# Two propagation passes of a graph network: a fifth of the destination blocks summed from gathered rows instead of adjacency blocks

## The chip, the cores and the metric

The kernel runs on one core of a Trainium2 chip. The metric is the device time of one execution in microseconds (us): the median of three runs. The engines are named as in the profile: PE is TensorE (its matmuls) and PEld its weight loads, DVE is VectorE, ACT is ScalarE, POOL is GpSimd, and SP is SyncE, which only issues transfers. All transfers run on 16 DMA engines that the issuing queues share.

## The reference

A graph of N = 6250 nodes with 128 features and E = 106,250 directed edges (`src`, `dst`, sorted by `dst`; 50,000 random edges in both directions and a loop on each node) goes through four layers, each followed by a residual and a layer norm. The change touches the second layer alone:

```python
norm_out = jnp.clip(out_deg, 1.0, None) ** (-0.5)
norm_in = jnp.clip(in_deg, 1.0, None) ** (-0.5)
h0 = h
x = h
for _ in range(3):
    msg = (x * norm_out[:, None])[src]
    agg = jax.ops.segment_sum(msg, dst, num_segments=N)
    x = 0.5 * (agg * norm_in[:, None]) + 0.5 * h0
return x @ W.T
```

The layers around it are an edge-feature layer with a small network (layer 0), an attention over the edges (8 heads, gathered keys and values), and a last layer that sums neighbours and applies two matrices.

## The kernel before

The nodes lie in NW = 49 windows of P = 128. A window has at most 18 x 128 = 2304 incoming edges (K = 18); where that does not hold, another branch of the program runs (`any_case`), which the profiled execution does not enter.

**Layer 0** goes through the windows in a loop. Beside its own work it counts the edges of each window into blocks of an adjacency matrix: VectorE makes 16-bit one-hots (lines 1100 and 1106), TensorE multiplies them (line 1626, weights taken as every second element of a tile), ScalarE copies the counts to `abuf`, and SP stores them in DRAM as `adj`: for each window 49 blocks of 128 x 128 counts in bf16 side by side, 1568 KB (line 534). At the end of a window VectorE writes the scaled node row z in two f16 halves, a high and a low part, to `zp[0]`: 256 columns per node (lines 1039 and 1042).

**The three passes** (`propagate`, line 1645) multiply with this adjacency. For each destination window TensorE runs 49 matmuls, one for each source window: weights `aslot[:, slot, s, :]` (128x128 bf16), moving `z[:, s, :]` (128x256 f16), summed in one of two halves of the PSUM tile `acc` (line 1654). SP loads the 1568 KB of a destination window into one of three slots of `aslot` (line 542), each load waiting until the window three before has been multiplied. VectorE reads the sum, scales it, adds half of the layer's input and writes the next z row into the other `zp` (lines 1177, 1178, 1181, 1039, 1042): five operations per window, each waiting for the one before. A pass starts when the 49 z rows of the pass before are there (`s_z`). The third pass carries the end of the layer: two transposes and two products per window on TensorE, layer norm, queries to `Q`, and keys and values through `store` to the DRAM table `kv_tab`, which GpSimd writes.

Passes 0 and 1 run the same code with no pieces in it. TensorE's, VectorE's and SP's code for a pass is a loop over groups of 6 windows (`windows`, `skewed`), so a window's instructions are fetched as part of a loop body.

**Attention** follows: per window GpSimd gathers 18 x 128 rows of 1 KB from `kv_tab` (line 672), one indirect DMA for each 128 edges; its code for TensorE, VectorE and ScalarE is written out for all 49 windows. ScalarE and GpSimd have nothing to do in passes 0 and 1.

The order on each queue is the order of the code; there is no planner. Semaphores that matter here: `s_z` counts z rows, `s_fagg` finished windows of a pass (it starts at 3), `s_facc` windows whose sum VectorE has read (it starts at 2), `s_a` the landed adjacency loads.

Of the kernel before, what the change touches and what calls it, by code (L numbers as in the profile page):

```python
# [35 lines left out]
D2 = 2 * D  # L36
# [9 lines left out]
L1_STEPS = 3  # L46
# [142 lines left out]
    return min(CHUNK_W, NW - CHUNK_W * g)  # L189


ROWS = max(2 * K * D2, 3 * NW * P // 2, 2 * K * D + WB * (P + BW) // 2)


def build(nc, A, out):
    ctx = ExitStack()
    with ctx:
# [12 lines left out]
        edge_tab = dram("edge_tab", (ER, 2, ROW), I32)  # L210
        off_tab = dram("off_tab", (NB + 1,), I32)
        adj = dram("adj", (NW, P, NW, P), BF16)
        drow_tab = dram("drow_tab", (NW, CHUNK), F16)


# [52 lines left out]
        aslot, at = carve(r_rows, 0, (3, NW, P), BF16)  # L268
        assert at <= ROWS

        rows = r_rows[:, 0:2 * K * D2].rearrange("p (b n) -> p b n", b=2)
        oh = r_oh[:, :].rearrange("p (b k n) -> p b k n", b=2, n=P)
        piece, at = carve(r_oh, K * P, (2, CHUNK_W, CHUNK_W, P), BF16)
# [56 lines left out]
        dloc, _ = carve(r_dst, 0, (NW, K))  # L330
        idx_cur = sb("idx_cur", [P, 2, K], I32)
        store = sb("store", [P, 2, D2])
        dloc16, _ = carve(store[:, :, :].rearrange("p b n -> p (b n)"), 0, (NW * K + 1,), F16)
        dloc16 = dloc16[:, 0:NW * K].rearrange("p (w k) -> p w k", k=K)
        iota_f = sb("iota_f", [P, P])
        gamma = sb("gamma", [P, 2])
        beta = sb("beta", [P, 2])
# [99 lines left out]
        s_store = sem("rows_to_store"); s_stored = sem("rows_stored"); s_free = sem("store_buffer_free")  # L437


        s_ap = [sem(f"piece_loaded{i}") for i in range(2)]; s_psum = sem("piece_summed"); s_pacc = sem("piece_accumulated")  # L440
        s_tl = [sem(f"tail_piece_loaded{i}") for i in range(TRING)]; s_tsum = sem("tail_summed"); s_tacc = sem("tail_accumulated")
        s_relu = sem("tail_relu_ready"); s_tout = sem("tail_product_ready"); s_tx = sem("tail_step"); s_tvar = sem("tail_variances_ready")
# [54 lines left out]
        def _(sp):  # L497
# [30 lines left out]
            def usual_case():  # L528
                sp.wait_ge(s_dloc, 1)
                sp.dma_start(drow_tab.rearrange("w (p k) -> p w k", p=P), dloc16[:, :, :]).then_inc(s_drowst, 16)  # L530

                def store_adjacency(w, G):
                    sp.wait_ge(s_evac, (w.v + 1) * (WB // EV) + CREDIT)
                    sp.dma_start(adj[bass.ds(w.v, 1), :, :, :].rearrange("a p w n -> p (a w n)"),
                                 abuf[:, w.mod(2), :, :].rearrange("p w n -> p (w n)")).then_inc(s_ab, 16)
                    sp.wait_ge(s_ab, (w.v + 1) * 16)
                    sp.sem_inc(s_abf, 1)
                windows(sp, 0, store_adjacency)

                def load_adjacency(w, G):  # L540
                    sp.wait_ge(s_fagg, G.v + 1)
                    sp.dma_start(aslot[:, G.mod(3), :, :].rearrange("p w n -> p (w n)"),
                                 adj[bass.ds(w.v, 1), :, :, :].rearrange("a p w n -> p (a w n)")).then_inc(s_a[G.mod(3)], 16)
                sp.wait_ge(s_edge, NW + CREDIT)
                for phase in range(L1_STEPS):
                    windows(sp, phase, load_adjacency, 6)

                def load_dst_row(w):
                    sp.wait_ge(s_ohT, w.v + 1)
                    sp.dma_start(drow[:, w.mod(2), :],  # L550
                                 drow_tab[bass.ds(w.v, 1), :].to_broadcast([P, CHUNK])).then_inc(s_drow[w.mod(2)], 16)

                def load_piece(c, g):
                    n = W(c.i, DG * c.rest + g, DG * c.unroll)
                    k = group_windows(g)
                    sp.wait_ge(s_psum, c.v * (DG + 1) + (g + 2 if g >= 2 else g + 1))
                    sp.dma_start(piece[:, n.mod(2), 0:k, :, :].rearrange("p w s n -> p w (s n)"),
                                 adj[CHUNK_W * g:CHUNK_W * g + k, :, bass.ds(c.v * CHUNK_W, CHUNK_W), :]
                                 .rearrange("w p s n -> p w (s n)")).then_inc(s_ap[n.mod(2)], 16)

                def load_attention(w, e, c, j, ahead):
                    if ahead == 2:
                        load_dst_row(w.plus(2))
                    if c is not None:
                        for g in PARTS_OF[j]:
                            if g < DG:
                                load_piece(c, g)
                sp.wait_ge(s_drowst, 16)
                load_dst_row(W(0, 0, 0))
                load_dst_row(W(0, 1, 0))  # L570
                attention(sp, load_attention)
                for g in range(DG):
                    k = group_windows(g)
                    if g == 0:
                        sp.wait_ge(s_agg, NW - 1 + CREDIT)
                    if g == 3:
                        sp.wait_ge(s_agg, NW + CREDIT)
                    if g >= TRING:
                        sp.wait_ge(s_tsum, g - TRING + 1)
                    sp.dma_start(tpiece[g % TRING][:, 0:k, :, :].rearrange("p w s n -> p w (s n)"),  # L580
                                 adj[CHUNK_W * g:CHUNK_W * g + k, :, NW - TAIL:NW, :]
                                 .rearrange("w p s n -> p w (s n)")).then_inc(s_tl[g % TRING], 16)
                for g in range(DG):
                    k = group_windows(g)
                    sp.wait_ge(s_norm, min(CHUNK_W * (g + 1), NW))
                    if k == CHUNK_W:
                        sp.dma_start(out[CHUNK_W * g * P:CHUNK_W * (g + 1) * P, :].rearrange("(w p) d -> p w d", p=P),
                                     X[:, CHUNK_W * g:CHUNK_W * (g + 1), :]).then_inc(s_outst, 16)
# [29 lines left out]
        def _(pool):  # L618
# [42 lines left out]
                windows(pool, phase, store_window)  # L661

            def usual_case():
                store_rows(0, kv_tab)

                def gather_window(w, G):
                    pool.wait_ge(s_idx, w.v + 1)
                    pool.wait_ge(s_agg, w.v + 1)
                    pool.sem_inc(s_spare, 1)
                    for g, (a, b) in enumerate(TILES8):  # L670
                        for k in range(a, b):
                            pool.indirect_dma_start(rows[:, w.mod(2), k * D2:(k + 1) * D2], None, kv_tab,  # L672
                                                    bass.IndirectOffsetOnAxis(ap=idx_cur[:, w.mod(2), k:k + 1], axis=0)
                                                    ).then_inc(s_gat[w.mod(2)][g], 16)
                windows(pool, 0, gather_window)
# [33 lines left out]
        def _(act):  # L709
# [144 lines left out]
            def usual_case():  # L854
                load_edges(W(0, 0, 0))
                skewed_twice(act, l0, lambda: copy_tables(1))
                windows(act, 0, l1_last)
                w0 = W(0, 0, 0)
                act.wait_ge(s_mm, MM2)
                copy(iota_ps, iota_f[:, :]).then_inc(s_iota, 1)  # L860
                indices(w0)
                indices(w0.plus(1))
                transposed_onehot(w0)
                attention(act, l2)
                tail()
# [32 lines left out]
        def _(dve):  # L898
# [252 lines left out]
            def l1_end(w, link, stores):  # L1151
# [12 lines left out]
                V.tensor_tensor(store[:, (stores * NW + w.rest) % 2, :], psA[:, D:3 * D], bqkv[:, D:3 * D], ALU.add).then_inc(s_store, 1)  # L1164
                dve.wait_ge(s_store, w.v + stores * NW + 1)

            def l1_steps(s0):
                for step in range(L1_STEPS):
                    last = step == L1_STEPS - 1
                    n1 = 6 if last else 3  # L1170
# [2 lines left out]
                    def l1(w, G, link=link, last=last, step=step):  # L1173
# [11 lines left out]
                            return  # L1185
                        l1_end(w, link, 0)
                        link.end()
                    windows(dve, step, l1, 6)
                    s0 += n1 * NW
                return s0  # L1190

# [332 lines left out]
        def _(pe):  # L1524
# [117 lines left out]
                l0_turn(None, w)  # L1642


            def propagate(phase, z, width, pieces):

                def step(w, e):
                    if w is not None:
                        G = w.plus(phase * NW)
                        pe.wait_ge(s_facc, G.v + 1)  # L1650
                        pe.wait_ge(s_a[G.mod(3)], (G.div(3) + 1) * 16)
                    for s in range(NW):
                        if w is not None:
                            m = mm(acc[:, G.mod(2), 0:width], aslot[:, G.mod(3), s, :], z[:, s, :],  # L1654
                                   start=(s == 0), stop=(s == NW - 1))
                        if e is not None and s in pieces:
                            pieces[s](e)
                    if w is not None:
                        m.then_inc(s_fagg, 1)
# [128 lines left out]
            def usual_case():  # L1788
# [9 lines left out]
                l0(W(0, NW - 1, 0), W(0, NW - 2, 0), W(0, NW - 3, 0))  # L1798
                l0(None, W(0, NW - 1, 0), W(0, NW - 2, 0))
                l0(None, None, W(0, NW - 1, 0))  # L1800
                propagate(0, zp[0], D2, {})
                propagate(1, zp[1], D2, {})
                propagate(2, zp[0], D2, {14: l1_turn, 18: l1_out, 37: l1_turn_x, 41: l1_qkv})
                expand(W(0, 0, 0), 0)
                expand(W(0, 0, 0), 1)
# [90 lines left out]
```

## Time and profile before

| | |
|---|---|
| time, median of three runs | 2981.99 us (2981.02 to 2982.19) |
| the profiled execution's own time | 2985.34 us |
| its span, first to last instruction | 2983.7 us |
| granted TensorE clock, mean over the span | 0.977 |
| PE busy | 2466.1 us (83%) |
| DVE busy | 1945.7 us (65%) |
| ACT busy | 1021.2 us (34%) |
| POOL busy | 975.9 us (33%) |
| DMA, mean over the span | 206 GB/s |

The kernel's time is that of the program's execution; the span leaves out 1.6 us around it. Stages of the span, by the trace: setup to about 240 us, layer 0 to 882, pass 0 from 882.4 to 1148.7, pass 1 to 1413, pass 2 to 1765, attention to about 2900, and the last layer's tail to 2983.7. The shares of busy time are averages over these stages; the clock is given in parts of full speed, 2.4 GHz.

### The profile page before, as it was taken

How to read it: one execution, taken by the hardware profiler on the slowest of the kernel's cores; microseconds unless marked ns; L12 is line 12 of the kernel's file. 1: busy time of each engine (PE TensorE's matmuls, PEld its weight loads, DVE VectorE, ACT ScalarE, POOL GpSimd, SP SyncE). 2: the span in 40 equal slices, each digit the busy share in tenths (PEclk: the TensorE clock that was granted, in tenths of full speed). 3: DMA queues.
4: the chain of work that ended last, by engine and by line, in shares of the span. 5: the costliest groups of instructions: out<-in, count | busy, mean ns of one | idle time of the engine just before them, and what ended most of it. 6: DMA issues, size and time to landing. Idle time of an engine off the chain costs nothing.

```text
span 2983.7 us, 53656 instructions
## 1 busy us (share of the span) xinstructions
PE 2466.1 (83%) x19142; PEld 1967.4 (66%) x19142; DVE 1945.7 (65%) x3852; ACT 1021.2 (34%) x1659; POOL 975.9 (33%) x1006
## 2 busy tenths in 40 slices
PE   7786777777779999999999975677777778777887
PEld 6675666666668888888777754555555555555554
DVE  8896999999963333332444445677777777777775
ACT  0004666666650000000111113445444444544444
POOL 1381000000000000000000017777777777777750
PEclk9999999999999999999999986799999999999998
DMA  3116555555568888888666644566666666666654
GB/s 83 9 23 154 222 224 223 215 216 214 215 238 300 300 299 292 301 300 301 234 240 246 234 163 130 163 199 197 207 202 201 194 203 205 200 200 209 200 180 120
DMA packets 215063, 615.69 MB, mean 206 GB/s; under 512 B 56445, under 2 KB 147287, under 8 KB 183601
## 3 DMA queue, kind: packets, MB, share of 16 engines
q1 hardware_dynamic: 161424, 432.82, 42.6%
q0 software_dynamic: 46480, 123.70, 13.6%
q10 hardware_dynamic: 7056, 57.81, 5.5%
q8 instruction: 65, 1.06, 0.1%
q14 instruction: 38, 0.30, 0.0%
HBM read 525.69 MB, written 89.38 MB: 206 GB/s over the span
## 4 chain that ended last, share of the span: by engine, by line
PE 51%; ACT 19%; DVE 13%; issue 8%; ACTq 3%; POOL 3%; DMA 3%; DVEq 1%; SPq 0%; POOLq 0%
PE acc L1654 23%; PE pair L1688 7%; ACT r_l L804 6%; DVE sc L1216 4%; PE acc L1606 4%; ACT r_zq L748 4%; PE pair L1705 3%; PE psA L1544 3%; ACT r_l L806 3%; POOL r_rows L672 3%; DVE r_rows L1214 2%; ACTq L731 2%; PE pair L1626 1%; PE psA L1677 1%; PE pair L1724 1%
## 5 line engine op out<-in xcount | busy, mean ns | idle before, releaser
L672 POOL DMA_INDIRECT r_rows<-kv_tab,idx_cur x882 | 835.4, 947 | 274.4 <-issue 272.6
L1654 PE MATMUL acc<-r_zq,r_rows 128*128 128x256 f16 x7203 | 820.3, 273 | 7.0 <-DVE r_zq L1042 3.7
L1654 PEld LDWEIGHTS acc<-r_zq,r_rows 128*128 128x128 bf16 x7203 | 711.1, 99 | 104.7 <-issue 10.8
L658 POOL DMA_DIRECT2D kv_tab<-store x49 | 26.5, 542 | 1508.8 <-DVE store L1164 1445.4
L1688 PE MATMUL pair<-r_zq,r_l 128*128 128x128 f32 x1764 | 239.7, 291 | 158.8 <-DVE r_rows L1214 88.2
L1705 PE MATMUL pair<-r_oh,r_w 128*128 128x512 bf16 (+1 forms) x1716 | 363.6, 367 | 0.0
L748 ACT CAST r_zq<-pair 128x784 bf16<-128x784 f32 x392 | 305.6, 836 | 165.3 <-PE pair L1626 164.7
L1688 PEld LDWEIGHTS pair<-r_zq,r_l 128*128 128x128 f32 x1764 | 216.9, 198 | 192.2 <-DVE r_rows L1214 108.3
L1762 PE MATMUL acc<-r_rows,r_oh 128*128 128x136 f32 x1764 | 227.3, 290 | 87.2 <-DVE r_rows L1228 87.2
L1762 PEld LDWEIGHTS acc<-r_rows,r_oh 128*128 128x128 f32 x1764 | 218.9, 198 | 108.7 <-issue 108.7
L1626 PE MATMUL pair<-r_rows 128*128 128x196 bf16 x1568 | 188.8, 252 | 105.8 <-ACT r_zq L748 62.6
L1705 PEld LDWEIGHTS pair<-r_oh,r_w 128*128 128x128 bf16 x1716 | 163.5, 98 | 169.7
L1177 DVE TENSOR_SCALAR yb<-acc,nin 128x128 f32<-128x128 f32 x147 | 51.5, 350 | 340.6 <-PE acc L1654 326.9
L792 ACT COPY xT<-psB 128x128 f32<-128x128 f32 x49 | 13.0, 265 | 724.3 <-PE psB L1665 724.3
L1626 PEld LDWEIGHTS pair<-r_rows 128*128 128x128 bf16 x1568 | 129.2, 98 | 151.3 <-ACT r_zq L748 78.8
L1606 PE MATMUL acc<-r_oh,r_rows 128*128 128x128 f32 x1764 | 218.0, 279 | 11.7 <-DMA r_rows<-in_edge_attr 11.7
L804 ACT ACTIVATE r_l<-r_tab,minus_p 128x2304 f32<-128x2304 f16 x49 | 219.8, 4485 | 0.0
L1606 PEld LDWEIGHTS acc<-r_oh,r_rows 128*128 128x128 f32 x1764 | 207.5, 194 | 12.1 <-issue 12.1
L1214 DVE TENSOR_TENSOR r_rows<-r_rows,pair 128x512 f32<-128x512 f32 (+1 forms) x245 | 146.4, 629 | 70.4 <-PE pair L1688 42.3
L1106 DVE TENSOR_TENSOR r_rows<-r_tab 128x1568 bf16<-128x1568 bf16 x196 | 188.4, 961 | 0.0
L818 ACT ACTIVATE acc<-sc 128x144 f32<-128x144 f32 x49 | 14.4, 294 | 506.0 <-DVE sc L1219 506.0
L1544 PE MATMUL psA<-r_rows 125*128 125x49 bf16 x1700 | 163.1, 269 | 29.6 <-DVE r_rows L922 29.3
(222 smaller groups left out, 3136.9 us busy)
## 6 DMA issues: line engine op xcount, KB each, us to landing
r_rows<-adj SPq DMA_DIRECT2D x147, 1568.0 KB, 7.1
adj<-r_zq SPq DMA_DIRECT2D x49, 1568.0 KB, 5.3
r_oh<-adj SPq DMA_DIRECT2D x132, 512.0 KB, 4.4
r_rows<-in_edge_attr ACTq DMA_DIRECT2D x49, 1152.0 KB, 5.7
r_tab<-drow_tab SPq DMA_DIRECT2D x49, 576.0 KB, 4.3
r_rows<-kv_tab,idx_cur POOLq DMA_INDIRECT x882, 3.1
r_rows<-adj SPq DMA_DIRECT2D x12, 640.0 KB, 4.7
kv_tab<-store POOLq DMA_DIRECT2D x49, 128.0 KB, 6.1
```

The source lines that it names most:

```text
L672: pool.indirect_dma_start(rows[:, w.mod(2), k * D2:(k + 1) * D2], None, kv_tab, bass.IndirectOffsetOnAxis(ap=idx_cur[:, w.mod(2), k:k + 1] ...
L748: copy(v, c.rearrange("p b (w n) -> p b w n", n=BN)).then_inc(s_evac, 1)
L804: nc.scalar.activation(ohT[:, :, :], drow[:, w.mod(2), :].rearrange("p (e k) -> p k e", k=K), ACT.Abs, bias=minus_p[:, :]).then_inc(s_dist, 1)
L1106: V.tensor_tensor(coh[:, q * QB // 2:(q + 1) * QB // 2, :, :], comb_t[:, bass.ds(at, QB)].rearrange("p (b t) -> p b t", t=2).unsqueeze(2). ...
L1214: V.tensor_tensor(kv[:, a:b, 0:D], kv[:, a:b, 0:D], qe, ALU.mult).then_inc(s_prod, 1)
L1544: m = mm(psA[:, at:at + NW], hlo[0:EP, par, :, j], hhi[0:EP, par, :, j], start=(first and j == 0), stop=(last and j == HJ - 1), skip_group ...
L1606: m = mm(acc[:, w.mod(2), 0:P], ea[:, w.mod(2), k, :], oh[:, w.mod(2), k, :], start=(k == 0), stop=(k == K - 1))
L1626: m = mm(pair[(b // EV) % 2][:, b // 2 % 2, at:at + BW], loh[:, b // 2, :, b % 2], coh[:, b // 2, :, b % 2], start=True, stop=True)
L1654: m = mm(acc[:, G.mod(2), 0:width], aslot[:, G.mod(3), s, :], z[:, s, :], start=(s == 0), stop=(s == NW - 1))
L1688: m = mm(pair[0][:, (w.mod(2) + g) % 2, at:at + D], ohT[:, k, :], at_window(Q, w), start=True, stop=True)
L1705: m = mm(pair[1][:, g % 2, 0:k * P].rearrange("p (w n) -> p w n", n=P), part, piece[:, n.mod(2), 0:k, s, :], start=(s == 0 and i == 0), st ...
L1762: m = mm(acc[:, 0, 0:D + H], oh[:, 0, k, :], r, start=(k == 0), stop=(k == K - 1))
```

## The change

Nine of the 49 destination windows (6, 11, ..., 46) are summed in passes 0 and 1 from their edges instead of from the adjacency. For this each z row is also written to DRAM (`z_tab[0]` by GpSimd during layer 0, `z_tab[1]` by ScalarE's queue during pass 0). GpSimd gathers, for each of the 18 groups of 128 edges of such a window, the z rows of their sources (128 rows of 512 B) into one of two buffers in `r_oh`; VectorE compares the edges' destinations, which are kept in a tile of their own, with 0..127 into an f16 one-hot (128 x 2304) in `r_l0`; and TensorE multiplies one-hot and rows, 18 matmuls of 128x256. The other 40 windows are multiplied as before. TensorE's, VectorE's and SP's code for the two passes is written out instead of looped; pass 2 keeps its code, with its slots counted on from the 80 dense windows.

```diff
+SPARSE = tuple(range(6, NW, 5))
+SPARSE_STEPS = 2
+GATHERED = [(t, w) for t in range(SPARSE_STEPS) for w in SPARSE]
+DENSE = [(t, w) for t in range(SPARSE_STEPS) for w in range(NW) if w not in SPARSE]
+def summed(t, w):
+    return t * NW + w + 1 + 3
...
+        z_tab = [dram(f"z_tab{t}", (NPAD, D2), F16) for t in range(SPARSE_STEPS)]
+        zrows, at = carve(r_oh, 0, (2, K, D2), F16)
+        oh16, at = carve(r_l0, 0, (2, K // 2, P, 2), F16)
...
-        dloc16, _ = carve(store[:, :, :].rearrange("p b n -> p (b n)"), 0, (NW * K + 1,), F16)
-        dloc16 = dloc16[:, 0:NW * K].rearrange("p (w k) -> p w k", k=K)
+        dloc16 = sb("dloc16", [P, NW, K], F16)
...
                 def load_adjacency(w, G):
+                    slot = w.plus(len(DENSE)).mod(3)
                     sp.wait_ge(s_fagg, G.v + 1)
...
-                for phase in range(L1_STEPS):
-                    windows(sp, phase, load_adjacency, 6)
+                for d, (t, w) in enumerate(DENSE):
+                    if d >= 3:
+                        sp.wait_ge(s_fagg, summed(*DENSE[d - 3]))
+                    sp.dma_start(aslot[:, d % 3, :, :].rearrange("p w n -> p (w n)"),
+                                 adj[w, :, :, :].rearrange("p w n -> p (w n)")).then_inc(s_a[d % 3], 16)
+                windows(sp, SPARSE_STEPS, load_adjacency, 6)
...
             def usual_case():                                  # GpSimd
+                def store_z(w, G):
+                    pool.wait_ge(s_z, w.v + 1)
+                    pool.sem_inc(s_spare, 1)
+                    pool.dma_start(z_tab[0][bass.ds(w.v * P, P), :], zp[0][:, bass.ds(w.v, 1), :].rearrange("p a d -> p (a d)")).then_inc(s_zst[0], 16)
+                windows(pool, 0, store_z)
+                for n, (t, w) in enumerate(GATHERED):
+                    if w == SPARSE[0]:
+                        pool.wait_ge(s_zst[t], 16 * NW)
+                    if n >= 2:
+                        pool.wait_ge(s_fagg, summed(*GATHERED[n - 2]))
+                    for k in range(K):
+                        pool.indirect_dma_start(zrows[:, n % 2, k, :], None, z_tab[t],
+                                                bass.IndirectOffsetOnAxis(ap=src_all[:, w, k:k + 1], axis=0)).then_inc(s_zg[n % 2], 16)
                 store_rows(0, kv_tab)
...
                 skewed_twice(act, l0, lambda: copy_tables(1))  # ScalarE
+                for w in range(NW):
+                    act.wait_ge(s_z, NW + w + 1)
+                    act.dma_start(z_tab[1][w * P:(w + 1) * P, :], zp[1][:, w, :]).then_inc(s_zst[1], 16)
...
+            def sparse_onehot(n):                              # VectorE
+                t, w = GATHERED[n]
+                if n >= 2:
+                    dve.wait_ge(s_fagg, summed(*GATHERED[n - 2]))
+                V.tensor_tensor(oh16[:, n % 2, :, :, :],
+                                dloc16[:, w, :].rearrange("p (k t) -> p k t", t=2).unsqueeze(2).to_broadcast([P, K // 2, P, 2]),
+                                rep_lo[:, :, :].unsqueeze(1).to_broadcast([P, K // 2, P, 2]), ALU.is_equal).then_inc(s_oh16, 1)
             def l1_steps(s0):
+                sparse_onehot(0)
+                sparse_onehot(1)
...
+                    if step < SPARSE_STEPS:
+                        for v in range(NW):
+                            l1(W(0, v, 0), W(0, step * NW + v, 0))
+                            if v in SPARSE:
+                                n = GATHERED.index((step, v)) + 2
+                                if n < len(GATHERED):
+                                    sparse_onehot(n)
+                    else:
+                        windows(dve, step, l1, 6)
...
+            def propagate_mixed(phase, z):                     # TensorE
+                pe.wait_ge(s_z, (phase + 1) * NW)
+                for w in range(NW):
+                    G = phase * NW + w
+                    pe.wait_ge(s_facc, G + 1)
+                    if w in SPARSE:
+                        n = GATHERED.index((phase, w))
+                        pe.wait_ge(s_oh16, n + 1)
+                        pe.wait_ge(s_zg[n % 2], (n // 2 + 1) * 16 * K)
+                        for k in range(K):
+                            m = mm(acc[:, G % 2, 0:D2], oh16[:, n % 2, k // 2, :, k % 2], zrows[:, n % 2, k, :], start=(k == 0), stop=(k == K - 1))
+                    else:
+                        d = DENSE.index((phase, w))
+                        pe.wait_ge(s_a[d % 3], (d // 3 + 1) * 16)
+                        for s in range(NW):
+                            m = mm(acc[:, G % 2, 0:D2], aslot[:, d % 3, s, :], z[:, s, :], start=(s == 0), stop=(s == NW - 1))
+                    m.then_inc(s_fagg, 1)
...
-                propagate(0, zp[0], D2, {})
-                propagate(1, zp[1], D2, {})
+                propagate_mixed(0, zp[0])
+                propagate_mixed(1, zp[1])
                 propagate(2, zp[0], D2, {14: l1_turn, 18: l1_out, 37: l1_turn_x, 41: l1_qkv})
```

## Rows read from the trace of the kernel before

**Rows 1.** Stages: stretch, length, busy us (x instructions) per engine, clock, DMA share, GB/s.
```profile
240.00:870.00 630.00, 491.13 (x3950) 407.12 (x3950) 560.54 (x1053) 425.47 (x922) 0.00 (x0) 0.99 0.56 213
882.40:1148.70 266.30, 264.46 (x2401) 235.89 (x2401) 79.94 (x245) 0.00 (x0) 0.00 (x0) 0.99 0.83 300
1148.70:1413.00 264.30, 262.37 (x2402) 234.95 (x2403) 79.94 (x246) 0.00 (x0) 0.00 (x0) 1.00 0.82 298
1765.50:2900.00 1134.50, 857.84 (x5544) 621.23 (x5545) 810.85 (x1408) 509.66 (x486) 836.44 (x884) 0.96 0.62 189
```
**Rows 2.** Lines, 882.4 to 1413: count, busy us, mean ns, idle before by releaser.
```profile
L1654 PE MATMUL acc<-r_zq,r_rows 128*128 128x256 f16 x4803 | 527.0, 273 | 7.0 <-DVE r_zq L1042 3.7 <-DMA r_rows<-adj 3.2
L1177 DVE TENSOR_SCALAR yb<-acc,nin 128x128 f32<-128x128 f32 x98 | 34.4, 351 | 321.2 <-PE acc L1654 321.2
```
**Rows 3.** Timeline of pass 0: start, duration, engine, line, operation, idle before.
```profile
881.46 0.35 DVE L1042 SCALAR_TENSOR_TENSOR r_zq<-X,nout,r_zq 128x128 f16<-128x128 f32 x1
...
890.28 0.35 DVE L1177 TENSOR_SCALAR yb<-acc,nin 128x128 f32<-128x128 f32 x1 [8.48 <-PE acc L1654]
...
917.02 0.35 DVE L1177 TENSOR_SCALAR yb<-acc,nin 128x128 f32<-128x128 f32 x1 [3.20 <-PE acc L1654]
...
1146.93 0.35 DVE L1177 TENSOR_SCALAR yb<-acc,nin 128x128 f32<-128x128 f32 x1 [3.09 <-PE acc L1654]
...
1148.35 0.35 DVE L1042 SCALAR_TENSOR_TENSOR r_zq<-xs,nout,r_zq 128x128 f16<-128x128 f32 x1
```
**Rows 4.** Timeline of layer 0: eight matmuls with every-second-element weights.
```profile
864.46 0.87 PE L1626 MATMUL pair<-r_rows 128*128 128x196 bf16 x8
```
**Rows 5.** Lines of VectorE by shape, layer 0 (first three) and attention (the last).
```profile
L1106 DVE TENSOR_TENSOR r_rows<-r_tab 128x1568 bf16<-128x1568 bf16 x176 | 169.2, 961 | 0.0
L1100 DVE TENSOR_TENSOR r_rows<-r_tab 128x1024 bf16<-128x1024 bf16 x176 | 120.2, 683 | 1.8
L1017 DVE TENSOR_TENSOR r_oh<-r_dst,iota_f 128x2304 f32<-128x2304 f32 x45 | 114.7, 2550 | 0.0
...
L1296 DVE TENSOR_TENSOR yb<-yb,X 128x128 f32<-128x128 f32 x47 | 13.7, 292 | 1.6
```
**Rows 6.** Gathers beside the histogram (timeline), and line 920's min/median/max ns over the kernel.
```profile
141.41 0.93 POOL L648 DMA_INDIRECT r_st<-edge_tab,row_i  x1 [0.30 <-issue]
...
145.01 2.97 POOL L648 DMA_INDIRECT r_st<-edge_tab,row_i  x1 [0.30 <-issue]
...
L920 DVE TENSOR_TENSOR r_rows<-r_oh,r_st x50: 2407/2424/2453, 15.4 to 203.0; 125x4352 bf16<-125x4352 bf16 x50
```
**Rows 7.** GpSimd's issues: busy, mean, idle before; then min/median/max ns, first and last start.
```profile
L672 POOL DMA_INDIRECT r_rows<-kv_tab,idx_cur x882 | 835.4, 947 | 274.4 <-issue 272.6
...
L672 POOL DMA_INDIRECT r_rows<-kv_tab,idx_cur x882: 940/946/1041, 1777.5 to 2883.7; - x177
...
L658 POOL DMA_DIRECT2D kv_tab<-store x49: 539/539/595, 1426.4 to 1774.4; - x49
```
**Rows 8.** Queues (packets, MB, share of span) and issues (KB each, median us to landing).
```profile
q0 software_dynamic: 46480, 123.70, 13.6%
...
q8 instruction: 65, 1.06, 0.1%
...
r_rows<-adj SPq DMA_DIRECT2D x147, 1568.0 KB, 7.1
...
r_rows<-kv_tab,idx_cur POOLq DMA_INDIRECT x882, 3.1
...
kv_tab<-store POOLq DMA_DIRECT2D x49, 128.0 KB, 6.1
...
r_oh<-adj SPq DMA_DIRECT2D x11, 128.0 KB, 2.7
```
**Rows 9.** Stages as in rows 1, the stretch in which three loads are under way.
```profile
882.00:888.00 6.00, 5.57 (x31) 4.10 (x32) 0.00 (x0) 0.00 (x0) 0.00 (x0) 0.59 1.00 421
```

More of the change, by code:

```diff
@@ L269, in build @@
         assert at <= ROWS
+        zrows, at = carve(r_oh, 0, (2, K, D2), F16)
+        assert at <= 2 * K * P
+        oh16, at = carve(r_l0, 0, (2, K // 2, P, 2), F16)
+        assert at <= K * P
         rows = r_rows[:, 0:2 * K * D2].rearrange("p (b n) -> p b n", b=2)
@@ L437, in build @@
         s_store = sem("rows_to_store"); s_stored = sem("rows_stored"); s_free = sem("store_buffer_free")
+        s_zst = [sem(f"z_rows_stored{t}") for t in range(SPARSE_STEPS)]; s_zg = [sem(f"z_rows_gathered{i}") for i in range(2)]
+        s_oh16 = sem("sparse_onehot_ready")
         s_ap = [sem(f"piece_loaded{i}") for i in range(2)]; s_psum = sem("piece_summed"); s_pacc = sem("piece_accumulated")
@@ L540, in load_adjacency @@
                 def load_adjacency(w, G):
+                    slot = w.plus(len(DENSE)).mod(3)
                     sp.wait_ge(s_fagg, G.v + 1)
-                    sp.dma_start(aslot[:, G.mod(3), :, :].rearrange("p w n -> p (w n)"),
-                                 adj[bass.ds(w.v, 1), :, :, :].rearrange("a p w n -> p (a w n)")).then_inc(s_a[G.mod(3)], 16)
+                    sp.dma_start(aslot[:, slot, :, :].rearrange("p w n -> p (w n)"),
+                                 adj[bass.ds(w.v, 1), :, :, :].rearrange("a p w n -> p (a w n)")).then_inc(s_a[slot], 16)
                 sp.wait_ge(s_edge, NW + CREDIT)
-                for phase in range(L1_STEPS):
-                    windows(sp, phase, load_adjacency, 6)
+                for d, (t, w) in enumerate(DENSE):
[4 more added lines that the diff above has]
+                windows(sp, SPARSE_STEPS, load_adjacency, 6)
                 def load_dst_row(w):
@@ L1187, in l1 @@
                         link.end()
-                    windows(dve, step, l1, 6)
+                    if step < SPARSE_STEPS:
[7 more added lines that the diff above has]
+                        windows(dve, step, l1, 6)
                     s0 += n1 * NW
@@ L1650, in step @@
                         pe.wait_ge(s_facc, G.v + 1)
-                        pe.wait_ge(s_a[G.mod(3)], (G.div(3) + 1) * 16)
+                        A = w.plus(len(DENSE))
+                        pe.wait_ge(s_a[A.mod(3)], (A.div(3) + 1) * 16)
                     for s in range(NW):
                         if w is not None:
-                            m = mm(acc[:, G.mod(2), 0:width], aslot[:, G.mod(3), s, :], z[:, s, :],
+                            m = mm(acc[:, G.mod(2), 0:width], aslot[:, A.mod(3), s, :], z[:, s, :],
                                    start=(s == 0), stop=(s == NW - 1))
```

## The prediction

> **What bounds the kernel now.** I read the stages first, then the two passes by line, then single instants of the timeline, then the engines and queues that get new work. In the stages [rows 1] the reader is to see that TensorE is busy for 264.46 of 266.30 us in pass 0 and 262.37 of 264.30 us in pass 1, at a granted clock of 0.99 and 1.00, while ScalarE and GpSimd issue nothing there (x0) and VectorE works for 80 us. By line [rows 2], 4803 matmuls run with 7.0 us of idle in front of them in all, and VectorE waits 321.2 us for them, so the passes end when TensorE ends. A window of a pass takes 5.347 us: line 1177 reads window 5 at 917.02 and window 48 at 1146.93 [rows 3], and 229.91 / 43 = 5.347. That is 49 matmuls of 109.1 ns; the 273 ns in the row of the line is the time of one matmul including its pipeline. So work taken off TensorE in these passes shortens the kernel until something else is late.
>
> **TensorE's part.** Eighteen windows (9 in each of two passes) lose 49 matmuls and get 18 with 256 columns each: 18 x 109.1 ns = 1.96 us instead of 5.347, a gain of 3.38 us per window and 18 x 3.38 = 60.9 us in all. The price of the new matmul rests on two rows: the columns and types of the moving operand are those of line 1654 (128x256 f16), and weights taken as every second 16-bit element, as the new one-hots are, load today at line 1626, eight matmuls of 196 columns in 0.87 us, 0.109 us each with the tail of the last one [rows 4]. If instead each of the 18 took the whole 273 ns, the window would be 4.9 us and the gain 8 us; nothing in those two rows shows it. I take 109.1 ns.
>
> **VectorE.** A 16-bit one-hot of 2304 elements: 1024 elements took 683 ns and 1568 took 961 ns [rows 5], so 0.511 ns per element more, 1.34 us. If the mixture of f16 and bf16 runs at the f32 pace, it is the 2550 ns of line 1017 [rows 5]. It stands behind window v's chain, which is five operations from 1146.93 to 1148.70, 1.77 us [rows 3], and before the next window's, due 5.347 us after; 1.77 + 2.55 is still early, so either is hidden beside TensorE. What queues behind it is the next window's read of the accumulator, which has two halves. The first two one-hots run while TensorE is in window 0. Cost nothing; if the cover were gone, 18 x 1.34 = 24 us.
>
> **GpSimd in layer 0.** The 49 stores of z rows run where GpSimd is idle today (x0 in the layer-0 row [rows 1]), and nothing before pass 0 waits for them. Could they slow VectorE, which is busy 560 of 630 us there? Line 920 stayed within 2407 to 2453 ns over the whole histogram [rows 6], though GpSimd gathered beside its second half. I take nothing; the upper end is 49 x 0.54 us = 26 us if each store held VectorE for the 539 ns that a store occupies GpSimd [rows 7], and no reason makes it a gain.
>
> **GpSimd in the passes.** Each sparse window needs 18 gathers. Today's gathers come every (835.4 + 272.6) / 882 = 1.256 us and land after 3.1 us [rows 7, 8]; both have 128 rows, the new ones of half the bytes, so I keep 1.256: 22.6 us per sparse window. TensorE's cycle of four dense windows and a sparse one is 4 x 5.347 + 1.96 = 23.35 us, so GpSimd fits with 0.74 us to spare. Against that stands the new one-hot. Near the histogram a gather took 0.93 us when it fell between them and up to 2.97 us beside lines 920 and 922, which run on VectorE without a break there [rows 6]; so a one-hot can hold a gather up for its own length, and GpSimd's cycle is 22.6 to 23.9 us (25.2 at 2.55 us). I take 23.9: 0.6 us per cycle later than TensorE.
>
> **The start of each pass.** In pass 0 the last z row is ready at 881.46 + 0.35 = 881.8 [rows 3]. Behind it: two one-hots that may hold the store's issue (0 to 2.7 us), the issue 0.54 us, 6.1 us to landing as for a kv_tab store [rows 8], 18 gathers 22.6 us and 3.1 us to landing: 914.2 to 916.9. TensorE wants them when window 5 is done, at 917.0. In pass 1 the stores go through ScalarE, idle today, and land in 2.7 us (128 KB on a hardware queue) to 6.1 us [rows 8]: T + 0.35 + 2.7 + 22.6 + 3.1 = T + 28.8 to T + 32.2, wanted at T + 6 x 5.347 = T + 32.1. Both are met with 0 to 3 us over. Eight cycles at 0.6 us take 4.8 us from that, so a pass ends 0 to 5 us late: I take 2.5 us in pass 0 and 1.5 us in pass 1, 4 us. The bounds are 0 (no hold-up) and, with 25.2 us, 8 x 1.85 - 2.5 = 12 us per pass, 24 in both.
>
> **The transfers.** SP's loads go from 98 to 80 in these passes and each still has two windows or more (10.7 us) against 7.1 us to landing [rows 8]; behind an SP wait stand only later loads. The 16 engines have per cycle four loads, 18 gathers and, in pass 0, five stores of z_tab 1. At the 421 GB/s of the stretch 882 to 888 [rows 9] a load of 1.606 MB takes 3.81 us. The software queue's 13.6% of the span, 406 us, over 882 gathers gives at most 0.46 us per 128 KB; a gather of half that takes 0.23 us by bytes and 0.46 us by rows. Sum by bytes: 15.2 + 4.1 + 1.2 = 20.5 us, under 23.35; by rows 15.2 + 8.3 + 2.3 = 25.8 us in pass 0 and 23.5 in pass 1, which costs (25.8 - 23.35) x 9 + 0.15 x 9 = 23 us. I take the bytes, as the 0.46 also holds the stores and small gathers of that queue, and price the rest as a rival. That 300 GB/s are moved in the passes now at a share of 0.83 [rows 1] is no ceiling, since 421 were.
>
> **TensorE's code.** 80 dense windows are written out instead of looped. In today's first turn of the loop, windows 1 to 5, which run that code for the first time, take (917.02 - 890.28) / 5 = 5.348 us each [rows 3], as later turns do; attention runs 5544 written-out matmuls [rows 1]. I take nothing.
>
> **The sum.** 60.9 - 4 = 57 us. The profiled execution took 2985.3 us (span 2983.7 and 1.6 around it), 3.35 above the median of the three runs: 2985.3 - 57 - 3.35 = 2925 us.
>
> **The rivals.** (a) Transfers or GpSimd pace the passes in part: with 23 us for the transfers by rows, or 24 us for a GpSimd cycle of 25.2 us, the time is 2985.3 - 60.9 + 24 - 3.35 = 2945 us. For it: the gathers are small rows and the margin of GpSimd is 0.74 us in 23.35. Against it: 0.46 us is an upper end, and the 2.55 us one-hot is the f32 form.
> (b) Slower: the 16 transfer engines become the bound throughout. If loads cannot go faster beside gathers than 0.83 x 5.347 = 4.44 us and each gather costs 0.46 us, a cycle takes 17.8 + 8.3 + 2.3 = 28.4 us in pass 0 and 26.1 in pass 1, against 5 x 5.347 = 26.7 today: 1.7 x 9 - 0.6 x 9 = 10 us more, 2992 us. It decides from the point where four loads, 18 gathers and the stores pass 26.7 us. Against it is the row with 421 GB/s. The Trainium skill (DMA: Bandwidth & Descriptors, Bandwidth) calls transfers under 64 KB descriptor-dominated and lists 0.95 us for one of 64 KB; an estimate by that page would be 18 x 0.95 + 15.2 = 32.3 us per cycle and some 3083 us. The 882 gathers of twice that size at no more than 0.46 us do not bear this out.
> (c) Nothing gained: fetching the written-out code stalls TensorE. Queue 8 brought 65 packets [rows 8] for a program whose written-out part has some 5900 matmuls, so at least 90 per packet; 3460 more matmuls are at most 38 packets, and 1.6 us of stall for each would eat the 61 us: 2982 us. The first turn of the loop shows no such stall.
> (d) Nothing gained either: every VectorE operation that reads two tensors of SBUF holds the gathers up for its length, the short ones too. A window's chain has two of them, ten in a cycle of five windows, some 0.32 us each: 22.6 + 1.34 + 3.2 = 27.1 us per cycle, and a pass takes 6 x 5.347 + 8 x 27.1 + 1.96 + 2 x 5.347 = 262 us as today: 2981 us. Against it: attention has such short operations too (line 1296, 292 ns [rows 5]), and its 882 gathers stay within 940 to 1041 ns [rows 7]. The Trainium skill (SBUF — State Buffer, Who interferes with whom) has a VectorE instruction with two SBUF inputs contend with a GpSimd instruction that reads SBUF, and the one that issues second wait for the whole of the other; the long operations of rows 6 agree with that, the short ones of attention do not show it.
>
> **How the numbers follow.** The forecast 0.68 (its own range 2918 to 2934), rival (a) 0.20, rivals (c) and (d) 0.03 each, rival (b) 0.06. The range of 8 in 10 takes in most of (a): 2917 to 2951. What a measurement of this kernel can tell from no change is 0.2%, 6 us: faster 0.88, same 0.06, slower 0.06.
>
> **What would show it.** In the profile after, passes 0 and 1 should take some 237 us each, dense windows 5.35 us, sparse ones 2.0 us, with TensorE's waits for z rows under 5 us per pass and those for adjacency near the 3.2 us of now; gathers near 0.95 us with one in 18 at about 2 us; everything before and after as long as today. It is wrong where dense windows stretch (transfers, code), where the wait in front of the sparse windows grows from one to the next (GpSimd), or where layer 0 is longer (stores).

## The result, and the profile after

The changed kernel took 2928.35 us (median of four runs, 2925.70 to 2930.47) against 2981.52 before (2981.02 to 2982.19): a ratio of 0.9821 with a 95% interval of 0.9804 to 0.9838, 53 us less. The forecast was 2925 us.

Stages of the profiled execution, columns as in [rows 1]:

```profile
240.00:870.00 630.00, 492.80 (x3959) 408.26 (x3959) 560.75 (x1053) 426.07 (x924) 25.36 (x47) 0.99 0.57 218
...
880.00:1114.70 234.70, 232.97 (x2120) 207.90 (x2121) 93.95 (x251) 0.00 (x0) 159.03 (x163) 0.99 0.95 340
1114.70:1353.00 238.30, 233.10 (x2119) 207.84 (x2118) 90.73 (x252) 0.00 (x0) 157.56 (x162) 0.99 0.88 315
...
1706.00:2841.00 1135.00, 860.05 (x5558) 623.38 (x5556) 811.85 (x1408) 508.96 (x486) 836.13 (x884) 0.96 0.62 189
```

Layer 0 and attention run as before [rows 1]: in stretches of the same length the engines are busy for the same time, with GpSimd's 25 us of stores in layer 0 now. The passes shrank, TensorE still fills them, and GpSimd is busy for two thirds of each. The transfers went from 300 and 298 to 340 and 315 GB/s. In what follows a sparse window is one that is summed from its edges, a dense one is multiplied with the adjacency, and a cycle is a sparse window with the four dense ones behind it. The first instants of each pass, and of the one after, on TensorE (start, duration, line, count, idle before):

```profile
881.35 33.52 PE L1715 MATMUL acc<-r_zq,r_rows 128*128 128x256 f16 x294 [4.40 <-DMA r_rows<-adj]
915.20 2.13 PE L1710 MATMUL acc<-r_oh,r_l 128*128 128x256 f16 x18 [0.33 <-DMA r_oh<-z_tab,src_all]
917.16 21.56 PE L1715 MATMUL acc<-r_zq,r_rows 128*128 128x256 f16 x196
938.56 2.13 PE L1710 MATMUL acc<-r_oh,r_l 128*128 128x256 f16 x18
940.52 21.56 PE L1715 MATMUL acc<-r_zq,r_rows 128*128 128x256 f16 x196
...
1116.99 32.27 PE L1715 MATMUL acc<-r_zq,r_rows 128*128 128x256 f16 x294 [1.87 <-DVE r_zq L1079]
1152.59 3.05 PE L1710 MATMUL acc<-r_oh,r_l 128*128 128x256 f16 x18 [3.33 <-DMA r_oh<-z_tab,src_all]
1155.43 22.35 PE L1715 MATMUL acc<-r_zq,r_rows 128*128 128x256 f16 x196
1177.62 2.13 PE L1710 MATMUL acc<-r_oh,r_l 128*128 128x256 f16 x18
...
1355.84 7.16 PE L1728 MATMUL acc<-r_zq,r_rows 128*128 128x256 f16 x64 [1.87 <-DVE r_zq L1079]
```

A sparse window occupies TensorE from 938.56 to 940.52, 1.96 us, and a cycle takes 940.52 - 917.16 = 23.36 us. Pass 0 goes from 881.35 to 1116.99, 235.6 us where it was 266.3, and pass 1 to 1355.84, 238.9 us where it was 264.2 (1148.76 to 1412.91 in the trace of before): 30.7 and 25.3 us, 56 together. The other 3.7 us by which the spans differ lie outside the passes: the execution profiled before took 3.35 us more than its median, and this one is the fastest of four. Pass 1 gave back 5 us in one place: TensorE came to its first sparse window at 1149.3, waited 3.33 us for its rows, and the 18 matmuls and the 196 behind them then took 3.05 and 22.35 us instead of 2.13 and 21.56.

What the chain of waits has for the two starts (start, length, transfer):

```profile
880.19 5.71 DMA z_tab<-r_zq
907.49 7.58 DMA r_oh<-z_tab,src_all
...
1116.97 5.74 DMA z_tab<-r_zq
...
1144.19 8.27 DMA r_oh<-z_tab,src_all
```

The reader is to see the store of the last z row and the 18th gather of the first sparse window. The gather landed 7.58 and 8.27 us after its issue, where gathers in attention took 3.1 in the median [rows 8]. The clock behind the wait, in stretches (columns as in [rows 1]):

```profile
1149.30:1152.60 3.30, 0.01 (x1) 0.04 (x2) 1.63 (x5) 0.00 (x0) 2.69 (x3) 1.00 0.97 321
1152.60:1154.00 1.40, 1.40 (x12) 1.18 (x13) 0.00 (x0) 0.00 (x0) 0.96 (x2) 0.87 0.91 358
1154.00:1155.40 1.40, 1.40 (x8) 1.01 (x7) 0.00 (x0) 0.00 (x0) 0.95 (x1) 0.50 0.98 378
1155.40:1158.00 2.60, 2.60 (x19) 2.03 (x17) 2.18 (x6) 0.00 (x0) 1.97 (x3) 0.68 0.54 185
1158.00:1160.00 2.00, 2.00 (x21) 1.80 (x19) 0.72 (x1) 0.00 (x0) 1.70 (x2) 1.00 0.18 53
```

After 3.3 us without a matmul the granted clock was at its lower level, 1.2 GHz (0.50), for part of the next 5 us. The lines of both passes, columns as in [rows 2]:

```profile
L1715 PE MATMUL acc<-r_zq,r_rows 128*128 128x256 f16 x3920 | 433.3, 273 | 6.3 <-DMA r_rows<-adj 4.4 <-DVE r_zq L1079 1.9
...
L696 POOL DMA_INDIRECT r_oh<-z_tab,src_all x324 | 316.1, 975 | 135.0 <-issue 101.6 <-DMA z_tab<-r_zq 33.5
L1710 PE MATMUL acc<-r_oh,r_l 128*128 128x256 f16 x324 | 39.2, 276 | 3.7 <-DMA r_oh<-z_tab,src_all 3.7
...
L1208 DVE TENSOR_TENSOR r_l<-dloc,r_tab 128x2304 f16<-128x2304 f16 x18 | 24.3, 1352 | 0.0
```

TensorE waited 3.7 us for gathered rows in all, in front of the two first sparse windows, and for an adjacency load only at the start of pass 0.

### The profile page after: what moved, and what is told of

Same layout as the page of the kernel before. It is cut to its first block, busy times and chain, and to the rows that moved or that the text cites. A ratio compares the mean times of both kernels' runs of the same rounds, so it can differ in the third digit from the quotient of the medians.

```text
span 2924.0 us, 51935 instructions
## 1 busy us (share of the span) xinstructions
PE 2405.2 (82%) x18584; PEld 1913.3 (65%) x18584; DVE 1973.8 (68%) x3870; ACT 1021.2 (35%) x1659; POOL 1318.1 (45%) x1379
## 4 chain that ended last, share of the span: by engine, by line
PE 48%; ACT 20%; DVE 13%; issue 8%; DMA 3%; POOL 3%; ACTq 3%; DVEq 1%; POOLq 0%; SPq 0%
PE acc L1715 12%; PE pair L1762 7%; ACT r_l L838 6%; PE acc L1728 5%; DVE sc L1271 4%; PE acc L1661 4%; ACT r_zq L782 4%; PE pair L1779 4%; ACT r_l L840 3%; PE psA L1599 3%; POOL r_rows L706 2%; DVE r_rows L1269 2%; ACTq L765 2%; PE pair L1681 1%; PE pair L1798 1%
## 5 line engine op out<-in xcount | busy, mean ns | idle before, releaser
L1715 PE MATMUL acc<-r_zq,r_rows 128*128 128x256 f16 x3920 | 433.3, 273 | 6.3 <-DMA r_rows<-adj 4.4
L1715 PEld LDWEIGHTS acc<-r_zq,r_rows 128*128 128x128 bf16 x3920 | 384.5, 98 | 52.2 <-issue 4.6
L696 POOL DMA_INDIRECT r_oh<-z_tab,src_all x324 | 316.1, 975 | 135.0 <-issue 101.6
L688 POOL DMA_DIRECT2D z_tab<-r_zq x49 | 26.4, 539 | 614.6 <-DVE r_zq L1079 614.6
L1728 PE MATMUL acc<-r_zq,r_rows 128*128 128x256 f16 x2401 | 293.6, 273 | 1.9 <-DVE r_zq L1079 1.9
L1728 PEld LDWEIGHTS acc<-r_zq,r_rows 128*128 128x128 bf16 x2401 | 240.2, 100 | 43.8 <-issue 10.8
```

Of the source, the lines that this page charges most:

```text
L696: pool.indirect_dma_start(zrows[:, n % 2, k, :], None, z_tab[t], bass.IndirectOffsetOnAxis(ap=src_all[:, w, k:k + 1], axis=0)).then_inc(s_ ...
L1715: m = mm(acc[:, G % 2, 0:D2], aslot[:, d % 3, s, :], z[:, s, :], start=(s == 0), stop=(s == NW - 1))
L1728: m = mm(acc[:, G.mod(2), 0:width], aslot[:, A.mod(3), s, :], z[:, s, :], start=(s == 0), stop=(s == NW - 1))
```

## The experiments

The theory behind them: TensorE paces both passes, and what is missing from the full 60.9 us is lost where each pass starts, since the first rows land late. The rivals: GpSimd's cycle, the transfers, or the written-out code pace the passes.

**The change once more.**

> The changed kernel once more, as the yardstick for the other three of this series. Theory: TensorE paces both passes except at the first sparse window of each, and pass 1 loses about 5 us there (3.33 us of waiting for the last gather and 1.7 us of matmuls at half the granted clock behind the wait). Then every profiled execution shows a pass 0 of 235 to 237 us, a pass 1 of 237 to 240 us and a time of 2925 to 2931 us. Rival: the 5 us are chance of one execution; then pass 1 comes out at 234 us here.

2930.15 us (five runs, 2927.41 to 2931.19), ratio 0.9822 (0.9809 to 0.9835) to 2983.47 in this series. Pass 0 took 239.6 us and pass 1 236.8. TensorE waited 2.29 us for gathered rows in pass 0 and 2.89 in pass 1: the loss is there again, but how it falls on the passes differs, pass 0 is longer than expected, and pass 1 lies just under its range. The rows of the two first sparse windows:

```profile
916.21 2.81 PE L1710 MATMUL acc<-r_oh,r_l 128*128 128x256 f16 x18 [2.29 <-DMA r_oh<-z_tab,src_all]
918.81 22.59 PE L1715 MATMUL acc<-r_zq,r_rows 128*128 128x256 f16 x196
...
1154.86 2.12 PE L1710 MATMUL acc<-r_oh,r_l 128*128 128x256 f16 x18 [2.89 <-DMA r_oh<-z_tab,src_all]
```

Behind the 2.29 us the 18 matmuls took 2.81 us and the 196 behind them 22.59; behind the 2.89 us nothing was longer than without a wait. With the longer wait, that is 3.7 of the 3.9 us by which this pass 0 exceeds the one above. The passes together are 476.4 us against 530.5 before, 54.1 less.

**The sparse windows one place later.**

```diff
-SPARSE = tuple(range(6, NW, 5))
+SPARSE = tuple(range(7, NW, 5))
```

> The nine sparse windows are 7, 12, ..., 47 instead of 6, 11, ..., 46: the same matmuls, gathers and one-hots, the first sparse window 5.35 us later in each pass. Theory (the start of pass 1 is late by store, 18 gathers and a landing of 8 us): the wait in front of the first sparse window disappears in both passes, the clock stays up, pass 1 takes 234 us instead of 238.9, and the time is 5 us under the changed kernel, 2922 to 2924 us. Rival (GpSimd's cycle of 23 to 24 us paces the windows behind the first): the wait moves to later sparse windows and the time stays at 2928 us.

2923.68 us (five runs, 2921.99 to 2927.35), ratio 0.9801 (0.9788 to 0.9814): 6.5 us under the changed kernel in the same series, and the shortest time here of a version that sums every block. TensorE's rows of the start of pass 0, of pass 1 and of the start of pass 2:

```profile
881.53 34.81 PE L1715 MATMUL acc<-r_zq,r_rows 128*128 128x256 f16 x294 [2.66 <-DVE r_zq L1079]
916.81 5.51 PE L1715 MATMUL acc<-r_zq,r_rows 128*128 128x256 f16 x49 [0.47 <-DMA r_rows<-adj]
...
1118.40 37.62 PE L1715 MATMUL acc<-r_zq,r_rows 128*128 128x256 f16 x343 [1.87 <-DVE r_zq L1079]
1155.85 2.13 PE L1710 MATMUL acc<-r_oh,r_l 128*128 128x256 f16 x18
...
1352.09 7.16 PE L1728 MATMUL acc<-r_zq,r_rows 128*128 128x256 f16 x64 [1.87 <-DVE r_zq L1079]
```

In both passes the first sparse window follows seven dense ones without a wait for gathered rows, and none behind it waits for them either. Pass 1 takes 233.7 us, within 0.3 of 40 x 5.347 + 9 x 1.96 = 231.5 us and the 1.9 us between passes. So the late first delivery is all that GpSimd costs the passes.

Pass 0 took 236.9 us: its first 294 matmuls needed 34.81 us, where those of pass 1 in the changed kernel needed 32.27, and one adjacency load came 0.47 us late. The granted clock was 0.50 from 881.5 to 886.0 us here, and 0.50 from 881.3 to 884.0 in the first profile of the change. A slow start of pass 0 is there without the change too (264.46 us of matmuls in pass 0 and 262.37 in pass 1 [rows 1], a clock of 0.59 over its first 6 us [rows 9]); how long it lasts differs from execution to execution by more than 1 us.

**The written-out code alone.**

```diff
-SPARSE = tuple(range(6, NW, 5))
+SPARSE = ()
...
-                windows(pool, 0, store_z)
...
-                    act.dma_start(z_tab[1][w * P:(w + 1) * P, :], zp[1][:, w, :]).then_inc(s_zst[1], 16)
...
-                sparse_onehot(0)
-                sparse_onehot(1)
```

> The code of passes 0 and 1 written out as in the change, but with all 49 windows multiplied from the adjacency: no stores, gathers or one-hots. Theory (TensorE's written-out code costs nothing): passes of 266 and 264 us as before the change, and a time within 2 us of 2981.5. Rival (fetching written-out code stalls TensorE): with 1 us for each of some 38 more code packets the passes take 38 us more together, 3020 us.

2984.39 us against 2983.47, ratio 1.0002 (0.9993 to 1.0011). The starts of passes 0, 1 and 2:

```profile
881.88 265.19 PE L1697 MATMUL acc<-r_zq,r_rows 128*128 128x256 f16 x2401 [2.66 <-DVE r_zq L1063]
1148.93 262.28 PE L1697 MATMUL acc<-r_zq,r_rows 128*128 128x256 f16 x2401 [1.86 <-DVE r_zq L1063]
1413.08 7.16 PE L1710 MATMUL acc<-r_zq,r_rows 128*128 128x256 f16 x64 [1.87 <-DVE r_zq L1063]
```

Passes of 267.1 and 264.2 us, 2401 matmuls in a row without a gap: the code costs nothing that can be measured (0.1%), and rival (c) falls.

**The added work alone.**

```diff
-DENSE = [(t, w) for t in range(SPARSE_STEPS) for w in range(NW) if w not in SPARSE]
+DENSE = [(t, w) for t in range(SPARSE_STEPS) for w in range(NW)]
...
                     if n >= 2:
                         pool.wait_ge(s_fagg, summed(*GATHERED[n - 2]))
+                        pool.wait_ge(s_zg[n % 2], (n // 2) * 16 * K)
...
+                for i in range(2):
+                    pool.wait_ge(s_zg[i], len(GATHERED) // 2 * 16 * K)
...
+                    if step >= 1:
+                        dve.wait_ge(s_zst[step - 1], 16 * NW)
...
-                    if w in SPARSE:
+                    if (phase, w) not in DENSE:
```

> Everything that the change adds beside TensorE (the stores of z rows, 324 gathers, 18 one-hots) is issued, but all 49 windows are multiplied from the adjacency, and nothing reads the gathered rows. Theory (the transfers have room: a load takes 3.81 us of the 16 engines, a 64 KB gather 0.23 us): five windows want 5 x 3.81 + 4.1 + 1.2 = 24.4 us of transfers in 26.7 us of matmuls, the passes stay at 266 and 264 us, and the time is 2982 to 2986 us. Rival (a gather costs by its rows, 0.46 us): 19.1 + 8.3 + 2.3 = 29.7 us in pass 0 and 27.4 in pass 1, 27 and 6 us more, 3015 us, with TensorE waiting for adjacency loads.

2986.25 us, ratio 1.0010 (1.0001 to 1.0019), 2.8 us above the kernel before. TensorE in the two passes:

```profile
881.40 114.64 PE L1720 MATMUL acc<-r_zq,r_rows 128*128 128x256 f16 x1029 [2.94 <-DMA r_rows<-adj]
996.98 101.80 PE L1720 MATMUL acc<-r_zq,r_rows 128*128 128x256 f16 x931 [0.94 <-DMA r_rows<-adj]
1099.32 48.30 PE L1720 MATMUL acc<-r_zq,r_rows 128*128 128x256 f16 x441 [0.54 <-DMA r_rows<-adj]
1149.49 262.37 PE L1720 MATMUL acc<-r_zq,r_rows 128*128 128x256 f16 x2401 [1.86 <-DVE r_zq L1082]
1413.73 7.16 PE L1733 MATMUL acc<-r_zq,r_rows 128*128 128x256 f16 x64 [1.87 <-DVE r_zq L1082]
```

The passes took 268.1 and 264.2 us. Two late loads cost 1.5 us in pass 0, where the z stores run beside them, and none in pass 1, although all 98 loads and all gathers are there: five loads in 26.7 us, a denser stream than the change's four in 23.4. A gather priced by its rows would have cost 33 us; rival (b) falls, and with it the part of rival (a) that is transfers.

**Eleven sparse windows.**

```diff
-SPARSE = tuple(range(6, NW, 5))
+SPARSE = tuple(range(6, NW, 4))
```

> Eleven sparse windows per pass (6, 10, ..., 46) instead of nine. Theory (GpSimd needs 18 x 1.28 = 23.0 us per sparse window and has 0.4 us to spare at five windows per cycle): at four windows TensorE's cycle is 3 x 5.35 + 1.96 = 18.0 us and GpSimd's 23.0 us, TensorE waits about 5 us in front of each sparse window, a pass takes 35 + 10 x 23.0 + 1.96 + 10.7 = 278 us, and the time is some 80 us above the changed kernel, 3005 us, up to 3040 if the clock falls behind each wait. Rival (the gathers are hidden and TensorE alone counts): four more windows save 4 x 3.38 us, 2915 us.

3009.43 us (two runs, 3007.71 to 3011.16), ratio 1.0089 (1.0060 to 1.0118): slower than before the change, as expected of the theory. Who waited for whom (total us, times, longest), and rows of TensorE's timeline:

```profile
PE acc L1710 <- DMA r_oh<-z_tab,src_all: 72.8, 21, 6.2
```

```profile
937.39 4.00 PE L1710 MATMUL acc<-r_oh,r_l 128*128 128x256 f16 x18 [3.57 <-DMA r_oh<-z_tab,src_all]
960.00 2.13 PE L1710 MATMUL acc<-r_oh,r_l 128*128 128x256 f16 x18 [1.68 <-DMA r_oh<-z_tab,src_all]
...
983.90 3.84 PE L1710 MATMUL acc<-r_oh,r_l 128*128 128x256 f16 x18 [5.73 <-DMA r_oh<-z_tab,src_all]
...
1143.12 2.75 PE L1710 MATMUL acc<-r_oh,r_l 128*128 128x256 f16 x18 [3.50 <-DMA r_oh<-z_tab,src_all]
```

TensorE waits 21 times at the 22 sparse windows, and 18 matmuls take 3.84 us behind a long wait. From the second to the eleventh sparse window of pass 0 the distance is (1143.12 - 937.39) / 9 = 22.9 us, GpSimd's 23.0 and not the 18.0 of TensorE's work. The two theories lie 90 us apart, and the measured time is within 5 us of one: with four windows to a cycle GpSimd is the bound.

**Lighter loads.**

```diff
+                    part = NW if d < 3 else 12
-                    sp.dma_start(aslot[:, d % 3, :, :].rearrange("p w n -> p (w n)"),
-                                 adj[w, :, :, :].rearrange("p w n -> p (w n)")).then_inc(s_a[d % 3], 16)
+                    sp.dma_start(aslot[:, d % 3, 0:part, :].rearrange("p w n -> p (w n)"),
+                                 adj[w, :, 0:part, :].rearrange("p w n -> p (w n)")).then_inc(s_a[d % 3], 16)
```

> The changed kernel with each adjacency load of passes 0 and 1 behind the third cut to 12 of its 49 blocks, so that the sums of the dense windows use old blocks; matmuls, gathers, one-hots and waits are the same. Theory (the late landing of the gathers, 7.6 and 8.3 us in front of the first sparse windows against 3.1 us in attention, is queueing behind adjacency loads): the last gather of the first sparse window lands in 3 to 4 us, the store of the last z row in under 4 us, the wait in front of the first sparse window of pass 1 disappears, and pass 1 takes 234 us. Rival (rows of 512 B land late by themselves): the landing stays at 7 to 8 us and the wait at about 3 us.

2920.65 us (two runs; the dense sums use old blocks here, so only times count), no wait for gathered rows, pass 1 from 1114.94 to 1348.63, 233.7 us. The first gather, which waits for the store of the last z row, started 3.5 us after that store's issue. The landing of the 18th gather can't be read here, since TensorE came later than it: it was under 7.4 us, which settles nothing. So the same with the sparse windows at 5, 10, ..., 45:

> light_loads (the adjacency loads behind the third cut to 12 of 49 blocks, old blocks in the sums) with the sparse windows at 5, 10, ..., 45, so that TensorE reaches the first of them before its rows are there and the landing of the last gather can be read. In pass 1 the store lands after 3.5 us and the 18th gather is issued 24.7 us behind the last z row; window 5 is reached at 26.8. Theory (the landing of 7 to 8 us in the changed kernel is queueing behind adjacency loads): the 18th gather lands 3 to 4 us after its issue, and TensorE waits 1 to 2 us there. Rival (rows of 512 B land late by themselves): it lands after 7 to 8 us, and TensorE waits 5 to 6 us.

2926.95 us (two runs). The wait came, but in pass 0 and not, as expected, in pass 1, where the rows were in time. The 18th gather in the chain of waits, and TensorE's rows at that point:

```profile
907.73 3.68 DMA r_oh<-z_tab,src_all
```

```profile
911.55 4.00 PE L1711 MATMUL acc<-r_oh,r_l 128*128 128x256 f16 x18 [3.44 <-DMA r_oh<-z_tab,src_all]
915.34 22.37 PE L1716 MATMUL acc<-r_zq,r_rows 128*128 128x256 f16 x196
```

The gather landed after 3.68 us instead of 7.58, in the same pass and 0.2 us from the same point of the span. In pass 1 the 18th gather was issued at 1144.35 and TensorE reached its window at 1147.9 without a wait, so it landed in under 3.6 us, instead of 8.27. The rows are of the same size and come from the same tables; the loads beside them are lighter. So what makes the landing late is the adjacency loads beside it, and not rows of 512 B by themselves.

**One tensor less from SBUF.**

```diff
+                copy(psB[:, 0:P], iota_f[:, :]).then_inc(s_iops, 1)
...
-                                rep_lo[:, :, :].unsqueeze(1).to_broadcast([P, K // 2, P, 2]), ALU.is_equal).then_inc(s_oh16, 1)
+                                psB[:, 0:P].unsqueeze(1).unsqueeze(3).to_broadcast([P, K // 2, P, 2]), ALU.is_equal).then_inc(s_oh16, 1)
```

> The sparse one-hots compare with 0..127 in PSUM as f32 instead of the bf16 copy in SBUF, so that VectorE reads one tensor from SBUF; all else as in the change. Theory (a gather is held up by VectorE's second SBUF input): the one-hots take 2.5 us, no gather takes over 1.1 us, their mean falls from 975 to 945 ns, and the time stays within 3 us of the changed kernel, as no window behind the first waits for GpSimd. Rival (the hold-up comes with any VectorE operation of that length): with one-hots of twice the length the longest gathers reach 3 us, the mean grows to 1000 ns or more, and TensorE waits for z rows at later sparse windows.

2926.91 us (two runs), 1.4 and 3.2 us under the two medians of the change and within its runs. Here and in the changed kernel, the gathers' min/median/max ns:

```profile
L696 POOL DMA_INDIRECT r_oh<-z_tab,src_all x324: 940/944/1063, 885.9 to 1327.2; - x162
```

```profile
L696 POOL DMA_INDIRECT r_oh<-z_tab,src_all x324: 938/944/1874, 886.2 to 1330.9; - x162
```

The one-hots took 2547 ns instead of 1352 and held no gather: the longest is 1063 ns, the mean 945 instead of 975. So the hold-up does not come from VectorE being busy. The edit changed the pace of the one-hot along with its input, from 0.59 to 1.11 ns per element; that the slower pace alone does not prevent a hold-up is seen in one place of the kernel before, where an operation on two tensors in SBUF took 1.22 ns per element (the first pair of rows; the second is a one-hot of the changed kernel, start, duration, operation):

```profile
212.61 1.09 DVE L1002 TENSOR_TENSOR r_st<-r_st,bbase 112x896 f32<-112x896 int32 x1
213.02 1.49 POOL L648 DMA_INDIRECT r_st<-edge_tab,row_i  x1 [0.30 <-issue]
```

```profile
942.44 1.35 DVE L1208 TENSOR_TENSOR r_l<-dloc,r_tab 128x2304 f16<-128x2304 f16 x1
942.74 1.87 POOL L696 DMA_INDIRECT r_oh<-z_tab,src_all  x1 [0.30 <-issue]
```

In both the gather that was issued while VectorE worked ended 0.81 and 0.82 us after VectorE's operation. The second SBUF input is what the held gathers have in common. The time shows that nothing hung on it.

## Why the prediction was right

The forecast missed by 3 us of 53, and its range held. By its steps:

- **TensorE's part** held: 1.96 us for a sparse window, a cycle of 23.36 us for the 23.35 of the sum.
- **VectorE** held: 1352 ns for the 1.34 us; the f16 and bf16 mixture runs at the 16-bit pace. Nothing waited for it.
- **GpSimd in layer 0** held: 560.75 us of VectorE in the same 630 us, against 560.54 [rows 1].
- **GpSimd in the passes** was mis-sized. The term was 1.34 us of hold-up per cycle; measured, the mean gather is 975 ns against the median of 944, 18 x 0.031 = 0.56 us. At most one gather was held per one-hot, by 0.93 us at most: one that was already under way when the one-hot started was not held, and the next one lost only what was left of the one-hot. GpSimd needed 18 x 0.975 and 18 gaps of 0.30, 23.0 us, and stayed inside TensorE's cycle, so no lag was built up, where 4.8 us per pass were forecast.
- **The start of each pass** was the step that missed. The store's landing was right for pass 0 (5.71 for 6.1 us, and its issue took 0.54 us, not held by the two one-hots beside it), and in pass 1 it lay at the late end (5.74 of 2.7 to 6.1). The term of 3.1 us for the landing of the last gather, taken from attention at a transfer share of 0.62 [rows 1], was 7.58 and 8.27 us in passes at 0.95 and 0.88. Part of this was covered by an error of the sum the other way: it put 18 intervals of 1.256 us between the first issue and the last, where there are 17 (886.17 to 907.49, 21.3 us). Pass 1 began its first sparse window 3.33 us late and lost another 1.7 us to the lower clock, a term that the sum did not have. The forecast's 4 us of loss came to 4.9 in this execution (60.9 - 56.0) and to 6.8 in the other (60.9 - 54.1). That this is near 4 is luck: the lag of GpSimd that was to cause it did not occur, and the late first delivery with the clock behind it, which the sum had at nothing, took its place.
- **The transfers** held: over 880 to 920 the software queue moved 1.62 MB, 24.7 gathers or stores of 65.5 KB, at 14.6% of the engines, 0.146 x 40 / 24.7 = 0.24 us for each, where 0.23 by bytes was taken. The Trainium skill (DMA: Bandwidth & Descriptors, Bandwidth) lists 0.95 us for a transfer of 64 KB; as the price of each gather in a full stream the 0.24 us do not bear it out, and the measurement decides.
- **TensorE's code** held, by the experiment with the code alone, over 2401 matmuls in a row. Queue 8 brought 98 packets there and 93 in the change, in place of 65.

Of the rivals, (a) fell as well: transfers with all loads kept cost 1.5 us, and GpSimd's cycle of 23.0 us made no window behind the first wait. (b) and (c) fell in runs of their own. (d) fell with the gathers' median of 944 ns: ten short two-input operations per cycle left no mark on it, while the long one did. One-hots of 1.35 us with two SBUF inputs held gathers up to 1.87 us, and with one input in SBUF and one in PSUM the longest gather was 1.06 us. The Trainium skill (SBUF — State Buffer, Who interferes with whom) has a VectorE instruction with two SBUF inputs contend with a GpSimd instruction that reads SBUF; both numbers agree with it.

## What to carry to other kernels

Where an engine fills a stage without a gap, work taken off it comes back whole as long as each helper's cycle stays inside the engine's: 23.0 us in 23.36 was enough here, in all cycles but the first of each pass, whose rows have a landing in front of them that nothing covers. Take the landing of a transfer from a stretch with the same traffic beside it, not from the place where the same instruction runs today. When something is late only at the start, move its first use later before anything else: one changed number gave 6.5 us.

## What the runs showed of the hardware that was not expected

- The landing of a gather of 128 rows: 3.1 us in attention (share 0.62), 3.68 with light loads beside it (0.50, over 907 to 912), 7.58 and 8.27 in passes at 0.95 and 0.88, so the share alone does not give it; while the pace at which they were issued, 0.944 us and 0.30 between, did not change.
- A wait of TensorE can cost more than itself: behind 2.29 us 18 matmuls took 2.81 us, behind 3.33 us 3.05, behind 3.44 us 4.00, behind 5.73 us 3.84, instead of 2.13; behind 1.68 us they took 2.13 and behind 2.89 us 2.12. The length of the wait alone does not say which.
- GpSimd needs as long to issue a gather of 512 B rows (944 ns) as one of 1 KB rows (946 ns [rows 7]).
- A gather that GpSimd issued during a one-hot with two SBUF inputs ended 0.82 us after it and took up to 1.87 us. A direct store was not held: that of the last z row of pass 0 was issued at 880.19, between the start and the end of the first two one-hots (879.47 to 882.09), and took 0.54 us.
